# Counting the source nodes: the one-hots of the high bits made by GpSimd and ScalarE in place of VectorE

## What was changed

The VectorE loop makes only `one_lo`. GpSimd subtracts the high bits from the column of numbers into `far`, ScalarE squares that into `squared` and then forms relu(1 - squared) into `one_hi`, which is 1 where the difference is 0 and 0 elsewhere. `far` and `squared` have two buffers each and lie in memory of `same` and `picked`, which are idle in this loop. ScalarE's loop stands behind its copies of the start in program order.

```diff
@@ -325,7 +325,7 @@
         ps_lo, ps_key = st.ps("lo", [P, 8, P]), st.ps("key", [P, 8, P])
         weights_turned, padded, filler_ready, prefilled = (
             st.sem(n) for n in ("weights_turned", "padded", "filler_ready", "prefilled"))
-        same = st.sb("same", [P, G, P])
+        same, picked = st.sb("same", [P, G, P]), st.sb("picked", [P, G, HB])
         flat_same = same[:].rearrange("p g e -> p (g e)")
         gap_fill = flat_same[0:R, 0:256].rearrange("r (m f) -> r m f", f=4)
         pad_fill = flat_same[0:79, 256:276].rearrange("r (m f) -> r m f", f=4)
@@ -334,6 +334,9 @@
         assert EP - first_pad == 79 * 5
         weights_in, steps, paid = (st.sem(n) for n in ("weights_in", "steps", "paid"))
         hi_ready, products_ready = st.sem("hi_ready"), st.sem("products_ready")
+        far_ready, far_used = st.sem("far_ready"), st.sem("far_used")
+        far = flat_same[:, 296:296 + G * HB].bitcast(BF16).rearrange("p (s h g) -> p s h g", s=2, g=G)
+        squared = picked[:].rearrange("p g h -> p (g h)").bitcast(BF16).rearrange("p (s h g) -> p s h g", s=2, g=G)
         cleared, hot_ready, hot_used, counted, copied, summed = (
             st.sem(n) for n in ("cleared", "hot_ready", "hot_used", "counted", "copied", "summed"))
 
@@ -367,6 +370,15 @@
                 pool.wait_ge(filler_ready, 2)
                 pool.memset(gap_fill[:, :, 0], -1.0).then_inc(filler_ready, 1)
                 pool.memset(pad_fill[:, :, 0:2], float(N)).then_inc(filler_ready, 1)
+                pool.wait_ge(products_ready, 1)
+                pool.sem_inc(far_used, 2)
+                with pool.Fori(0, RS // 2) as i:
+                    for s in range(2):
+                        gi = 2 * i + s
+                        pool.wait_ge(far_used, 2 * i + s + 1)
+                        pool.tensor_tensor(far[:, s], column_g[:, 0:HB], per_tile(group(hi, gi), HB),
+                                           ALU.subtract).then_inc(far_ready, 1)
+                pool.wait_ge(far_ready, RS)
 
             @block.scalar
             def _(act):
@@ -383,6 +395,16 @@
                     act.copy(early_pay[:, :, f], buf).then_inc(early_ready, 1)
                 act.wait_ge(early_turned, 1)
                 act.copy(early_keys[:].rearrange("r (g e) -> r g e", e=P), ps_lo[0:EG, 0:G, :]).then_inc(early_ready, 1)
+                with act.Fori(0, RS // 2) as i:
+                    for s in range(2):
+                        gi = 2 * i + s
+                        act.wait_ge(far_ready, gi + 1)
+                        act.activation(squared[:, s], far[:, s], ACT.Square).then_inc(far_used, 1)
+                        act.wait_ge(far_used, gi + 3)
+                        act.wait_ge(hot_used, gi + 1)
+                        act.activation(one_hi[:, s], squared[:, s], ACT.Relu, bias=c.ones[:, 0:1], scale=-1.0
+                                       ).then_inc(hi_ready, 1)
+                act.wait_ge(hi_ready, RS)
                 if True:
                     act.wait_ge(counted, 1)
                     act.activation(counts[:], ps_counts[:, 0:HB], ACT.Identity, bias=c.ones[:, 0:1]).then_inc(copied, 1)
@@ -414,10 +436,7 @@
                             dve.wait_ge(hot_used, gi + 1)
                             dve.tensor_tensor(one_lo[:, s], column_g[:], per_tile(group(lo_bf, gi), P),
                                       ALU.is_equal).then_inc(hot_ready, 1)
-                            dve.tensor_tensor(one_hi[:, s], column_g[:, 0:HB], per_tile(group(hi, gi), HB),
-                                      ALU.is_equal).then_inc(hi_ready, 1)
                     dve.wait_ge(hot_ready, RS)
-                    dve.wait_ge(hi_ready, RS)
                 link(dve.tensor_single_scalar(bits, other, P - 1, ALU.bitwise_and))
                 link(dve.tensor_copy(next_lo[:], bits))
                 link(dve.tensor_single_scalar(bits, other, 7, ALU.arith_shift_right))
@@ -465,7 +484,6 @@
 
         one_lo_t = st.sb("one_lo_t", [P, 2, G, P])
         rank, at = st.sb("rank", [P, 2, G]), st.sb("at", [P, 2, G])
-        picked = st.sb("picked", [P, G, HB])
         at_i = st.sb("at_i", [P, T], I32)
         running = st.sb("running", [P, 2, HB])
         ps_run, ps_look = st.ps("run", [P, 512]), st.ps("look", [P, G, 64])
```

## The program it belongs to

```python
def reference(x, src, dst, edge_attr_16, edge_attr_3, edge_weight, edge_weight1, ...):
    edge_index = jnp.stack([src, dst])
    x = _layernorm(x + _L0_gnn_ref(x, ..., edge_index), axis=-1)     # attention, segment sums by src
    x = _layernorm(x + _L1_gnn_ref(x, ..., src, dst), axis=-1)       # attention, segment softmax by dst
    x = _layernorm(x + _L2_gnn_ref(x, edge_index, ...), axis=-1)     # attention, batch norm
    x = _layernorm(x + _L3_gnn_ref(x, edge_index, edge_weight, ...), axis=-1)  # two graph convolutions
    return x
```

## Baseline

| what | value |
|---|---|
| time, median of 3 runs | 8480.45 us (8476.12 to 8488.97) |
| the profiled execution: time, span | 8489.43 us, 8487.3 us |
| mean granted TensorE clock (1.00 is full) | 0.681 |
| counting loop, 60 to 80 us: VectorE busy | 18.52 of 20 us |
| the same stretch: TensorE matmuls busy, count | 14.82 of 20 us, 140 (20 groups) |
| the same stretch: ScalarE, GpSimd busy; granted clock | 0 and 0; 1.00 |

### Profiler output for the unedited kernel

The page is one execution under the profiler, slowest core; times in us unless marked ns, Lnnn a source line. Parts: engine busy times, 40 slices in busy tenths (PEclk is TensorE's granted clock), DMA queues, the critical chain, the costliest instruction groups (busy, mean ns, idle before and its releaser), DMA issues. The chain is left out here.

```text
span 8487.3 us, 122307 instructions
## 1 busy us (share of the span) xinstructions
PE 5355.9 (63%) x31965; PEld 4776.1 (56%) x31965; DVE 5161.2 (61%) x16638; ACT 2101.6 (25%) x4652; POOL 5963.7 (70%) x6139
## 2 busy tenths in 40 slices
PE   7888817888834787257777647777734444444444
PEld 5777817877833666246677636666634334443334
DVE  8888816666685888367778835655653333433335
ACT  1111201111114667235656532222110000000001
POOL 2777766777777777667777547777457777777776
PEclk9666558888866777678888865555655555655556
DMA  2000007888833665245555344444222222221222
GB/s 58 14 15 14 8 10 215 234 233 234 234 83 93 140 142 137 58 122 142 142 142 142 95 63 83 82 82 83 50 49 53 53 53 53 63 53 53 53 53 61
DMA packets 989247, 795.04 MB, mean 94 GB/s; under 512 B 419750, under 2 KB 864796, under 8 KB 988436
## 3 DMA queue, kind: packets, MB, share of 16 engines
q1 hardware_dynamic: 538722, 376.25, 17.8%
q0 software_dynamic: 208032, 353.87, 17.1%
q10 hardware_dynamic: 242060, 60.13, 3.2%
HBM read 690.16 MB, written 99.45 MB: 93 GB/s over the span
## 5 line engine op out<-in xcount | busy, mean ns | idle before, releaser
L1742 PE MATMUL conv_ps_sum<-conv_hot,conv_rows 128*128 128x128 f32 x3528 | 825.9, 426 | 1248.5 <-issue 1176.9
L1742 PEld LDWEIGHTS conv_ps_sum<-conv_hot,conv_rows 128*128 128x128 f32 x3528 | 761.4, 326 | 1313.1 <-issue 1255.1
L1647 POOL DMA_INDIRECT conv_rows<-x_table,dst_other x879 | 839.2, 955 | 417.2 <-issue 267.6
L640 POOL DMA_INDIRECT payload_src<-load_src_pay,load_src_at_i x831 | 824.1, 992 | 419.6 <-issue 271.1
L1689 DVE TENSOR_TENSOR acc<-acc,conv_ps_sum 128x128 f32 x1008 | 291.1, 289 | 1304.6 <-PE conv_ps_sum L1742 1301.2
L1204 POOL DMA_INDIRECT scores_rows<-kv_table,scores_idx x882 | 845.8, 959 | 308.8 <-issue 257.7
L1872 POOL DMA_INDIRECT attend_rows<-h_table,dst_other x879 | 831.2, 946 | 301.3 <-issue 267.7
L1647 POOL DMA_INDIRECT conv_rows<-conv_table,dst_other x879 | 839.0, 954 | 284.3 <-issue 284.3
L1872 POOL DMA_INDIRECT attend_rows<-xl_table,dst_other x879 | 833.6, 948 | 289.1 <-issue 266.8
L1940 PE MATMUL attend_ps_x<-attend_win,attend_hot_t 128*128 128x136 f32 (+1 forms) x3528 | 753.9, 322 | 192.3 <-DMA attend_rows<-xl_table,dst_other 121.9
L1940 PEld LDWEIGHTS attend_ps_x<-attend_win,attend_hot_t 128*128 128x128 f32 x3528 | 669.4, 261 | 208.9 <-issue 183.0
(11 more groups left out here) (498 smaller groups left out, 13783.2 us busy)
## 6 DMA issues: line engine op xcount, KB each, us to landing
attend_win<-xr_table SPq DMA_DIRECT2D x882, 68.0 KB
scores_win<-q_table ACTq DMA_DIRECT2D x882, 64.0 KB
spill<-scores_rows SPq DMA_DIRECT2D x126, 448.0 KB
place_dst_rows<-spill SPq DMA_DIRECT2D x126, 448.0 KB
attend_rel_all<-rel_flat_dst SPq DMA_DIRECT2D x252, 224.0 KB
place_dst_key_all<-key_rows_dst SPq DMA_DIRECT2D x77, 448.0 KB
x_nodes<-early_keys SPq DMA_DIRECT2D x42, 448.0 KB
place_dst_low_all<-low_rows_dst SPq DMA_DIRECT2D x77, 224.0 KB
```

The source lines that it names most:

```text
L640: pool.indirect_dma_start(o.payload, bass.IndirectOffsetOnAxis(ap=at_i[:, t:t + 1].bitcast(U32), axis=0), pay[:, t, :], None).then_inc(sca ...
L1647: pool.indirect_dma_start(rows[:, g % deep, t % G, :], None, table, bass.IndirectOffsetOnAxis(ap=o.other[:, t:t + 1].bitcast(U32), axis=0) ...
L1742: mm = pe.matmul(ps_sum[:, g % near, j, :], rows[:, g % deep, j, :], hot[:, g % near, j, :], start=True, stop=True)
```

## A guess before measuring

VectorE was taken to bound the counting loop, whose end moves the whole time one to one. With turns at 1.5 us per group it ends near 203, 66 us later, 64 net on 8480: 8542 us predicted, range 8490 to 8570.

## Timing with the edit

New time over old: 1.0039, so close to no change.

The changed kernel takes 8514.65 us (8512.99 to 8519.45) against 8480.45 us before: 34 us slower, a ratio of 1.0039, 95% interval 1.0029 to 1.005.

A forecast was written before the change was run, and what follows sets the result against it.

The forecast's parts named there:

- its cases: Counting loop: engines take turns (likeliest, 8542 us); no turns, ScalarE sets the pace (8503); Square and Relu overlap, no turns (8480).
- the case without turns: Counting loop: GpSimd runs undisturbed, ScalarE sets 1.15 us per group, loop ends at 162, 25 us later, time 8503.
- the end of the count moves the whole time one to one: Counting loop's end, 136.9 us before: offsets, first scatter and kernel end need the counts, so any delay there passes on fully.
- lets TensorE begin only near 24.0: Loop start: ScalarE begins behind the copy ending at 22.8 us, so TensorE's first group is ready near 24.0, not 17.
- the two engines take turns: Counting loop: one_lo and GpSimd's subtraction, each reading two SBUF operands, alternate, about 1.5 us per group; chance 0.6.
- The size of a turn: Counting loop: GpSimd's subtraction of 350 elements takes about 0.92 us, added to VectorE's 0.61: 1.53, less a little overlap.
- the 2 us to be won at the loop's end: End of counting loop: VectorE's earlier tail takes 2 us off the delay, 66 us becoming 64 net.
- the prediction's own sum: Whole kernel: loop ends 66 us later, 64 net, on top of the earlier time of 8480.
- The pace that ScalarE would set without turns: Counting loop: Square and Relu in turn, about 0.58 us each, make 1.15 us per group, above the earlier 1.0.

## Afterwards

### Why the prediction had the right cause and too large a size

The main cause: VectorE's compare of 896 elements and GpSimd's subtraction of 350 both read two operands in SBUF and take turns. VectorE gave away a compare that cost it 0.28 us per group, and with it a pause of 0.11, and waits 0.59 us per group for the subtraction instead: 1.20 us per group, where it was 1.00. That is 24.6 of the 31.4 us by which the count ends later; the other 6.7 are a later first group. With the compare's column in PSUM and nothing else of the chain changed, the subtractions fell from 1.24 to 0.81 us and the kernel from 8514.65 to 8493.6 us. With 120 subtractions that nobody needs put beside the old loop, the kernel rose from 8480 to 8547 us; with 120 memsets in their place it took 8486, which is no difference. The prediction, 8542 us, named this cause and put the loss at 62 us; it was 34. The time alone would not have told which of its cases came true: 8514.65 lies nearer to the 8503 that it gave for the case without turns, and that the two engines do take turns is known from the trace and the runs.

- That the end of the count moves the whole time one to one: held. The count ended 31.4 us later, the first scatter started 31.3 us later, the kernel took 34 us more (25 to 42 by the interval).
- That ScalarE, busy with copies up to 22.7 us, lets TensorE begin only near 24.0: held. The first product began at 23.86 us instead of 17.12. This is 6.7 us of the loss, and no later step gives it back; it is read from the trace, and no run took it away alone. With the turns taken away, a late start remained, and the count still ended 11.6 us later than before.
- That the two engines take turns: held, and was the step with the most doubt, given a chance of 0.6, with the remark that no row shows the two together. The trace of the kernel before does show such a pair, in a later layer: a VectorE op of five elements took 1.09 us beside a GpSimd sum, and 0.17 alone. The Trainium skill, SBUF — State Buffer, "Who interferes with whom", says that a VectorE instruction with two SBUF inputs contends with a GpSimd instruction that reads SBUF, not with one that only writes. These runs agree on both halves: 0.59 us lost per subtraction of 350 elements, nothing measurable per memset.
- The size of a turn: wrong, and this is the step that failed. It was put at 0.92 us, from float32 products of 640 and 896 elements, 2.1 ns per element and 0.17 fixed, and then all of that was taken to shut VectorE out. The subtraction of bf16 took 0.77 to 0.83 us where nothing held it up, and only 0.59 of it shut VectorE out: put beside the old loop for nobody, subtractions of 350 elements cost VectorE 0.59 us each and those of 560 elements 0.96, in proportion to the elements. So the pace was 0.61 + 0.59 = 1.20 us per group, not 1.5, and the count ended at 168 us, not 203. The pace accounts for that miss of 35 us: 0.3 us over 120 groups is 36. The time was off by less, 27 us: the 2 us to be won at the loop's end did not come, the forecast of 8542 lies 2 us under the prediction's own sum (8480 and 64 net), and the kernel lost 3 us more than the count, which is within the noise.
- The pace that ScalarE would set without turns, 1.15 us: too long, though it did not decide. Square and Relu took 494 and 587 ns, close to the 0.58 put for each, but the next Square starts before the Relu has ended, and the pair stood 1.0 us apart in the first groups (22.60, 23.62). With the column in PSUM the whole loop ran at 1.03 us per group, and TensorE mostly waited there for the slower compare, so ScalarE needs no more than that. That kernel took 8494 us, where the prediction put the case without turns at 8503.
- The 2 us to be won because VectorE, without one_hi, would leave the loop earlier: not won. VectorE left the loop 0.68 us ahead of the mark at its end, against 0.59 before, because one_lo was what TensorE waited for to the last.

### What to carry to other kernels

Before work goes from VectorE to GpSimd, look at what both read while they run side by side: with two SBUF operands on VectorE, a GpSimd op that reads SBUF cost VectorE 1.7 ns for each of GpSimd's elements here, 0.59 us per group, while the compare that was handed over had cost it 0.28. An operand of VectorE's in PSUM, or a GpSimd op that only writes, took the turns away here. A single SBUF operand did not always: a tensor_scalar of five elements took 1.39 us beside a GpSimd sum and 0.17 alone. Look first for a place in the trace at hand where the two engines already run side by side; here there was one. When an instruction's mean duration doubles with the same shape and both engines show no pause, as here (692 to 1284 ns), suspect that "busy" holds waiting.

### What the runs showed of the hardware that was not expected

A GpSimd subtraction of bf16 shut VectorE out for less than its own span: 0.59 us of some 0.82 for 350 elements. So about 0.2 us ran beside VectorE's compare, as far as the spans of GpSimd, which are rough, can tell. The wait was the same for a small and a large compare: 0.62 us on top of 0.28 and of 0.61.

The memory that an operand sits in had a price and a gain at once: with the column in PSUM as float32 the compare of 896 elements took 1087 ns, where with both operands in SBUF and GpSimd idle it took 692, and still the loop of the changed kernel was faster so, 1.03 us per group against 1.20. No run parts the memory from the type: a column of bf16 in PSUM, or of float32 in SBUF, was not measured.
